# A four-convolution graph layer: column halves of the array for the 64-feature sums, three spans' tables kept in SBUF

### What is the reference?

```python
def gcn_conv(x, src, dst, W, b, n):      # src, dst include one self-loop per node
    h = x @ W
    deg = zeros(n).at[dst].add(1.0)
    dinv = rsqrt(maximum(deg, 1e-12))
    norm = dinv[src] * dinv[dst]
    return segment_sum(h[src] * norm[:, None], dst, num_segments=n) + b

h = relu(gcn_conv(x, src, dst, W1, b1, n))       # 256 -> 128 features
z = relu(gcn_conv(h, src, dst, W2, b2, n))       # 128 -> 64
h = relu(gcn_conv(z, src, dst, W3, b3, n))       # 64 -> 128
x_hat = gcn_conv(h, src, dst, W4, b4, n)         # 128 -> 256
```

### What does the change do?

The second convolution's sum already has 64 features. The third is now summed ahead of its projection as well (64 features instead of 128); its bias enters by a matmul of a row of ones, and its relu moves to the write-back. For both, in the six full spans, a step's 512 columns are split: the first 256 go to PSUM partitions 0 to 63, the last 256 to partitions 64 to 127, by two matmuls with the same weights. Scaling, bias, projection and write-back follow that layout. The tables of spans 0, 1 and 6 are loaded once, into SBUF buffers of their own, and read from there by all four convolutions; the other four spans are loaded each time as before. Weights and biases of 64 rows are loaded twice, to both halves of the partitions.

```diff
-CONVS = ((128, "L2_gnn_b1", "L2_gnn_W2", 64), (64, "L2_gnn_b2", "L2_gnn_W3", 128),
-         (128, "L2_gnn_b3", None, 128), (128, None, "L2_gnn_W4", D))
+CONVS = ((128, "L2_gnn_b1", "L2_gnn_W2", 64), (64, "L2_gnn_b2", None, 64),
+         (64, None, "L2_gnn_W3", 128), (128, None, "L2_gnn_W4", D))
+KEPT = (0, 1, 6)
...
 def gcn_dense(net, hs):
...
-    SLOTS_IN, WIDE = NT, 10
-    STEPS = SPANS * NT
+    WIDE = 10
+    HALF = SPAN // 2
+    passing = [g for g in range(SPANS) if g not in KEPT]
     SCALE, BEND, PROJECT, TAKE = 5, 6, 8, 11
+    def tiles(g):
+        return range(4 * g, min(4 * g + 4, NT))
+
+    def width(g):
+        return len(tiles(g)) * P
+
+    def halved(c, g):
+
+        return CONVS[c][0] == 64 and width(g) == SPAN
+
+    def column_of(c, g, j):
+        n_out = CONVS[c][3]
+        return j // 2 * 512 + j % 2 * n_out if halved(c, g) else j * n_out
+
     with ExitStack() as ctx:
         s = net.scope("l2d", ctx)
-        counts = [s.sb(f"counts{b}", [P, SPAN], U16) for b in range(SLOTS_IN)]
+        counts = [s.sb(f"counts{b}", [P, SPAN], U16) for b in range(NT)]
+        kept = {g: s.sb(f"kept{g}", [P, NT * width(g)], U16) for g in KEPT}
...
-        w = {n: s.sb(n, [k, a[n].shape[1]]) for n, k in (("L2_gnn_W2", P), ("L2_gnn_W3", 64), ("L2_gnn_W4", P))}
-        bias = {n: s.sb(n, [k, 1]) for n, k in (("L2_gnn_b1", P), ("L2_gnn_b2", 64), ("L2_gnn_b3", P))}
+        w = {n: s.sb(n, [P, a[n].shape[1]]) for n in ("L2_gnn_W2", "L2_gnn_W3", "L2_gnn_W4")}
+        bias = {n: s.sb(n, [P, 1]) for n in ("L2_gnn_b1", "L2_gnn_b2")}
+        third_bias = s.sb("third_bias", [P, 2 * P])
...
         def load_counts(eng, g, t, k):
+            c = k // NT // SPANS
+            if c and g in KEPT:
+                return
             first_row = eng.value_load(net.cell_row[0:1, t * SPANS + g:t * SPANS + g + 1], min_val=0, max_val=P * (ITEMS - 1))
-            if k >= SLOTS_IN:
-                wait_cast(eng, k - SLOTS_IN)
-            eng.dma_start(counts[t][:, 0:width(g)], net.counts[bass.ds(first_row, P), 0:width(g)]).then_inc(counts_loaded[t], 16)
+            before = loads(c, g) - 1
+            if before:
+                eng.wait_ge(counts_loaded[t], 16 * before)
+            order = passing.index(g) + c * len(passing) if g in passing else 0
+            if order:
+                c_last, g_last = divmod(order - 1, len(passing))
+                wait_cast(eng, (c_last * SPANS + passing[g_last]) * NT + t)
+            eng.dma_start(taken_in(g, t), net.counts[bass.ds(first_row, P), 0:width(g)]).then_inc(counts_loaded[t], 16)
+
+        def taken_in(g, t):
+            return at(kept[g], t, width(g)) if g in KEPT else counts[t][:, 0:width(g)]
+
+        def loads(c, g):
+
+            if c == 0:
+                return g + 1
+            return SPANS + (c - 1) * len(passing) + (sum(1 for n in passing if n <= g) if g in passing else 0)
...
         @block.sync
         def _(sp):
-            for n, t in list(w.items()):
-                sp.dma_start(t[:, :], a[n]).then_inc(loaded, 16)
-            for n, t in list(bias.items()):
-                sp.dma_start(t[:, :], column(a[n])).then_inc(loaded, 16)
+            for n, t in list(w.items()) + list(bias.items()):
+                rows = a[n] if n in w else column(a[n])
+                for lo in range(0, P, rows.shape[0]):
+                    sp.dma_start(t[lo:lo + rows.shape[0], :], rows).then_inc(loaded, 16)
+            for n in range(2):
+                sp.dma_start(at(third_bias, n, P), spread(a["L2_gnn_b3"])).then_inc(loaded, 16)
...
             def project(n):
                 c, g = divmod(n, SPANS)
                 k_in, _, weights, n_out = CONVS[c]
-                pe.wait_ge(bent, n + 1) if c < 3 else pe.wait_ge(span_scaled, n + 1)
+                pe.wait_ge(bent, n + 1) if c < 2 else pe.wait_ge(span_scaled, n + 1)
                 if n >= 2:
                     pe.wait_ge(taken, n - 1)
+                sums = hT[n % 2] if c < 2 else scaled[n % 2]
+                if c == 2:
+                    for h in range(2 if halved(c, g) else 1):
+                        cols = min(len(tiles(g)), 2) * n_out
+                        pe.matmul(ps_p[:, n % 2, h * 512:h * 512 + cols], net.ones[h * 64:h * 64 + 1, :],
+                                  third_bias[h * 64:h * 64 + 1, 0:cols], start=True, stop=False)
                 for j, t in enumerate(tiles(g)):
-                    out = ps_p[:, n % 2, j * n_out:(j + 1) * n_out]
+                    out = ps_p[:, n % 2, column_of(c, g, j):column_of(c, g, j) + n_out]
+                    own = slice(0, k_in)
+                    if halved(c, g):
+                        own = slice(j // 2 * k_in, (j // 2 + 1) * k_in)
+                        j %= 2
                     if weights is None:
-                        ins = pe.transpose(out, at(hT[n % 2], j, P), net.ident[:, :])
+                        ins = pe.transpose(out, sums[own, j * P:(j + 1) * P], net.ident[own, own])
                     else:
-                        ins = pe.matmul(out, at(hT[n % 2] if c < 3 else scaled[n % 2], j, P)[0:k_in, :], w[weights][:, :], start=True, stop=True)
+                        ins = pe.matmul(out, sums[own, j * P:(j + 1) * P], w[weights][own, :], start=c != 2,
+                                        stop=c != 2 or j == 1 or t == tiles(g)[-1])
                 ins.then_inc(projected, 1)
 
             def multiply(c, g, t, n, k):
@@ -3340,14 +3382,21 @@
                 if g == 0 and c and t % 4 == 0:
                     pe.wait_ge(taken, (c - 1) * SPANS + t // 4 + 1)
                 wait_cast(pe, k)
-                pe.matmul(ps[0:k_in, n % 2, 0:width(g)], lhsT, wide[k % WIDE][:, 0:width(g)], start=t == 0, stop=False)\
-                    .then_inc(multiplied, 1)
+                if halved(c, g):
+                    pe.matmul(ps[0:k_in, n % 2, 0:HALF], lhsT, wide[k % WIDE][:, 0:HALF], start=t == 0, stop=False)
+                    ins = pe.matmul(ps[k_in:P, n % 2, 0:HALF], lhsT, wide[k % WIDE][:, HALF:SPAN], start=t == 0, stop=False)
+                else:
+                    ins = pe.matmul(ps[0:k_in, n % 2, 0:width(g)], lhsT, wide[k % WIDE][:, 0:width(g)], start=t == 0, stop=False)
+                ins.then_inc(multiplied, 1)
                 if t == PROJECT and n:
                     project(n - 1)
                 if t == NT - 1:
                     for j, own in enumerate(tiles(g)):
-                        ins = pe.matmul(ps[0:k_in, n % 2, j * P:(j + 1) * P], at(hs[c % 2], own, k_in), net.ident[:, :],
-                                        start=False, stop=own == tiles(g)[-1])
+                        lo = 0
+                        if halved(c, g):
+                            lo, j = j // 2 * k_in, j % 2
+                        ins = pe.matmul(ps[lo:lo + k_in, n % 2, j * P:(j + 1) * P], at(hs[c % 2], own, k_in), net.ident[:, :],
+                                        start=False, stop=own == tiles(g)[-1] or halved(c, g) and j == 1)
                     ins.then_inc(span_summed, 1)
 
...
             def scale(n):
                 c, g = divmod(n, SPANS)
@@ -3366,9 +3415,13 @@
                 dve.wait_ge(span_summed, n + 1)
                 if n >= 2:
                     dve.wait_ge(projected, n - 1)
-                    dve.wait_ge(bent, min(n - 1, 3 * SPANS))
-                dve.tensor_tensor(scaled[n % 2][0:k_in, 0:width(g)], ps[0:k_in, n % 2, 0:width(g)],
-                                  dinv_row[0:k_in, g * SPAN:g * SPAN + width(g)], ALU.mult).then_inc(span_scaled, 1)
+                    dve.wait_ge(bent, min(n - 1, 2 * SPANS))
+                cols = HALF if halved(c, g) else width(g)
+                for h in range(2 if halved(c, g) else 1):
+                    own, first = slice(h * k_in, (h + 1) * k_in), g * SPAN + h * HALF
+                    ins = dve.tensor_tensor(scaled[n % 2][own, 0:cols], ps[own, n % 2, 0:cols],
+                                            dinv_row[own, first:first + cols], ALU.mult)
+                ins.then_inc(span_scaled, 1)
...
             def bend(n):
                 c, g = divmod(n, SPANS)
-                if c == 3:
+                if c > 1:
                     return
                 k_in, b = CONVS[c][0], CONVS[c][1]
                 act.wait_ge(span_scaled, n + 1)
                 if n >= 2:
                     act.wait_ge(projected, n - 1)
-                act.activation(hT[n % 2][0:k_in, 0:width(g)], scaled[n % 2][0:k_in, 0:width(g)], ACT.Relu, bias=bias[b][:, :])\
+                rows, cols = (2 * k_in, HALF) if halved(c, g) else (k_in, width(g))
+                act.activation(hT[n % 2][0:rows, 0:cols], scaled[n % 2][0:rows, 0:cols], ACT.Relu, bias=bias[b][0:rows, :])\
                     .then_inc(bent, 1)
...
             def take(n):
@@ -3433,16 +3487,16 @@
                 n_out = CONVS[c][3]
                 act.wait_ge(projected, n + 1)
                 for j, t in enumerate(tiles(g)):
```

(24 more changed lines are left out.)

### What does the profiler show before the change?

How to read it: one execution, slowest core, us unless ns; L and a number is a source line. 1 busy time by engine, 2 the same in 40 slices (tenths; PEclk the granted TensorE clock), 3 DMA queues, 4 the chain that set the end, 5 groups by cost and what they waited for, 6 DMA issues and landing times. The chain is left out here.

```text
span 7757.8 us, 126308 instructions
## 1 busy us (share of the span) xinstructions
PE 5643.3 (73%) x24918; PEld 4052.1 (52%) x24919; DVE 4485.6 (58%) x14221; ACT 2812.5 (36%) x7539; POOL 3770.3 (49%) x4776
## 2 busy tenths in 40 slices
PE   6660888887465867777772677774999899688665
PEld 2330555655455755556552444543444677566554
DVE  4773777776424579989985555554322211688713
ACT  0000666664113335555551111111333233477511
POOL 0677677776322057777763555554332000377412
PEclk9995899998585689999995888887999799899787
DMA  8121444444163212222223444443443000355443
GB/s 322 42 65 40 115 113 110 113 113 103 38 190 82 65 52 57 58 58 58 57 47 52 138 138 130 140 133 97 135 139 110 13 12 8 96 156 156 84 144 117
DMA packets 863433, 755.85 MB, mean 97 GB/s; under 512 B 412972, under 2 KB 759078, under 8 KB 862898
## 3 DMA queue, kind: packets, MB, share of 16 engines
q1 hardware_dynamic: 675362, 393.51, 18.3%
q0 software_dynamic: 129344, 307.12, 14.0%
q10 hardware_dynamic: 58576, 53.63, 2.0%
HBM read 541.05 MB, written 215.01 MB: 97 GB/s over the span
## 5 line engine op out<-in xcount | busy, mean ns | idle before, releaser
L968 POOL DMA_INDIRECT l3e_rows<-table,l3e_idx x440 | 426.3, 969 | 817.0 <-DVE l3e_onehot L925 690.0
L2115 POOL TENSOR_SCALAR l1f_hot_near<-l1f_row_near,l1f_near_now 128x128 bf16<-128x128 bf16 x768 | 509.0, 676 | 283.2 <-PE l1fg_ps_n L2137 271.2
L3343 PE MATMUL l2d_ps<-l2d_wide,net_work 128*128 128x512 f32 (+3 forms) x1400 | 550.7, 550 | 10.2 <-DVE l2d_wide L3387 7.7
L968 POOL DMA_INDIRECT l1e_rows<-table,l1e_idx x440 | 436.8, 993 | 197.0 <-issue 93.0
L2836 PE MATMUL l1e_ps_row<-net_ident,l1e_logit 128*128 128x128 f32 x1760 | 313.3, 329 | 294.9 <-DVE l1e_logit L3024 281.4
L968 POOL DMA_INDIRECT l0e_rows<-table,l0e_idx x440 | 426.5, 969 | 147.5 <-issue 133.8
L1199 PE MATMUL l0e_ps_w<-l0e_wf,l0e_hidT 128*128 128x256 f32 x1760 | 470.2, 427 | 3.3 <-DVE l0e_hidT L1140 3.3
L2892 ACT ACTIVATE l1e_weighted<-l1e_rows,l1e_power 128x64 f32<-128x64 f32 x1760 | 463.0, 334 | 14.7 <-ACT l1e_power L2883 7.3
L746 POOL DMA_INDIRECT records_by_src<-l0n_rec_src,l0n_pos_at_src x390 | 395.3, 1013 | 134.4 <-issue 109.0
L1199 PEld LDWEIGHTS l0e_ps_w<-l0e_wf,l0e_hidT 128*128 128x128 f32 x1760 | 368.9, 215 | 159.7 <-issue 98.8
L2836 PEld LDWEIGHTS l1e_ps_row<-net_ident,l1e_logit 128*128 128x128 f32 x1760 | 245.1, 167 | 366.3 <-issue 305.2
(11 more groups left out here) (730 smaller groups left out, 15086.6 us busy)
## 6 DMA issues: line engine op xcount, KB each, us to landing
counts<-l1f_total ACTq DMA_DIRECT2D x384, 128.0 KB, 3.6
l2d_counts<-counts SPq DMA_DIRECT2D x312, 128.0 KB, 2.6
l2d_counts<-counts POOLq DMA_DIRECT2D x288, 128.0 KB, 3.0
l1fg_w_in<-in_L_ffn_W SPq DMA_DIRECT2D x32, 1024.0 KB
l1fg_w_out<-in_L_ffn_W SPq DMA_DIRECT2D x32, 1024.0 KB
records_by_dst<-l0n_blank_dst SPq DMA_DIRECT2D x1, 32560.0 KB
l3e_rec<-records_by_dst SPq DMA_DIRECT2D x110, 296.0 KB
l0e_rec_dst<-in_edge_attr SPq DMA_DIRECT2D x110, 192.0 KB
```

The costliest lines, as they stand in the source:

```text
L968: pool.indirect_dma_start(at(self.rows[b], k, self.width), None, self.table, bass.IndirectOffsetOnAxis(self.idx[b][:, k:k + 1], 0)).then_i ...
L2115: ins = pool.tensor_scalar(at(self.hot_near[u % self.HOTS], m, P), self.row_near[:, :], at(self.near_now[b], u * 2 + m, 1), None, ALU.is_e ...
L3343: pe.matmul(ps[0:k_in, n % 2, 0:width(g)], lhsT, wide[k % WIDE][:, 0:width(g)], start=t == 0, stop=False)\
```

### How fast was the old version?

| | before |
|---|---|
| median of 3 runs | 7753.49 us (7748.2 to 7756.11) |
| the profiled execution's own time | 7759.28 us |
| its span in the profile | 7757.8 us |
| mean granted TensorE clock, share of full | 0.854 |
| TensorE matmul busy, whole span | 5643.3 us (73%) |
| the four convolutions, first to last matmul of line 3343 | 5401.4 to 6001.3 us of the span |

### What was expected?

The prediction took TensorE to bound the second and third convolution. From 7753 us it took 105 us for shorter steps and added 5 us for late loads and extra bias matmuls: 7653 us, range 7620 to 7770.

### Faster or slower?

The edit saved 1.7% of the run time.

| | before | after |
|---|---|---|
| median of the comparison | 7754.8 us (4 runs) | 7624.45 us (4 runs, 7614.99 to 7629.23) |
| the profiled execution's own time and its span | 7759.28, 7757.8 us | 7629.23, 7627.1 us |
| the four convolutions, first to last matmul of the steps | 5401.4 to 6001.3 us | 5397.8 to 5869.8 us |

The ratio of after to before is 0.9832, with a 95% interval of 0.9815 to 0.9849: about 130 us less. The convolutions take 472 us instead of 600, which is 128 us less; so nothing of note was won or lost outside them.

What follows compares the result with a forecast made beforehand.

Steps and rivals of the forecast that it cites:

- What bounds the stretch: Second and third convolution: TensorE is the limit, busy 149.7 and 148.8 of 150 us; VectorE and ScalarE work 38 to 61.
- The time of a step: Split steps of the second and third convolution: four 256-column records with weight loads take 0.52 us instead of 0.87.
- The term for the steps: Second and third convolution: 300 split steps, each 0.35 us shorter, take 105 us off the kernel.
- The casts keep up: Casts feeding the split steps: ScalarE needs 0.63 us and VectorE 0.43 us for every second step, so they keep pace.
- The loads: Count loads in the split convolutions: DMA share near 0.8, lowered by kept spans; 5 us added for lateness and bias matmuls.
- The other side: Split steps: halves do not overlap for 32-bit data, 0.93 us a step, kernel 7776 us; slower by over 0.2%: chance 0.17.

### Why was the prediction right in its mechanism and short in its size?

The main cause of the measured outcome is that two 32-bit matmuls of 64 features, written to PSUM partitions 0 to 63 and 64 to 127, run at the same time. A step (one block of 128 source nodes by 512 destination nodes) of the second and third convolution fell from 0.86 to 0.43 us, 300 steps by 0.43 us are 129 us, and the median fell by 130 us (7754.8 to 7624.45). With the split taken back alone, and the kept tables and the third convolution's 64-feature sum left in, the kernel took 7762.78 us; with the step cut into the same two pieces but both on one half of the array it took 7763.45 us. So it is neither the narrower matmul nor the tables by themselves, but the second half of the array. Splitting the second convolution alone gave 7698.22 us, about half of the gain.

What bounds the stretch: right. The prediction said that TensorE sets the pace of the two convolutions, with the other engines at 38 to 61 of 150 us. After the change it is busy for 77.1 and 78.4 us of 79, at the full clock. The Trainium skill, page "TensorEngine Tiling (Array Packing)", section "Theoretical Speedup", puts the speedup of a dimension of 64 or less at up to 2x. This case's trace agrees: 0.86 against 0.43 us a step.

The time of a step: too long, and this is the step that missed. The prediction took 0.52 us instead of the floor of 0.44 (half of the step before), because it read from the trace before that the own term's short matmuls with their weight loads follow each other at 0.13 us, and it counted four such places a step. That reading divides the length of the group of eight, 1.04 us from 5673.20, by eight. The length runs on behind the start of the next matmul, which stands in the same timeline:

```profile
5674.08 7.89 PE L3343 MATMUL l2d_ps<-l2d_wide,net_work 128*64 128x512 f32 x18
```

From start to start the eight take 0.88 us, 0.11 us each, although a weight load of theirs lasts 0.14 us: the loads overlap even on one half of the array. Four places at 0.11 us are 0.44 us, so the trace before held no sign of a step longer than the floor. On two halves the places are also taken in pairs: the loads of the two halves start 0.01 us apart, and a pair of records of 256 columns starts every 0.21 us. The term for the steps came to 105 us and measured about 129; the forecast of 7653 us was 29 us too high, and the time lay 4 us above the lower end of the range.

The casts keep up: right. The weight loads of the split steps waited for a cast for 8.7 us in all over the two convolutions.

The loads: 5 us was put aside for late loads and the bias matmuls, on the ground that the kept tables take the traffic down. With the tables, VectorE waited 14.5 us for loads in the split steps, and TensorE only the 8.7 us above for casts. The bias matmuls took 0.63 us in each of six full spans, about 4 us, but the own terms, which the sum left out, gave back 0.44 us in each of twelve, about 5 us; so nothing was left of the 5 us. The prediction reckoned the limit of the loads as DMA engine share (0.8 for all spans), and that was the wrong limit; that the loads stayed a small term was in part luck. Without kept tables the kernel took 7666.98 us, 42.5 us more, at an engine share of only 0.70. With no table kept and each load's address a constant, the engines moved 259 GB/s in a window at a share of 0.83 and the kernel took 7627.49 us. What binds without the kept tables is thus the issue of the loads with an address read into a register ahead of each: with it GpSimd issues one load per 1.22 us, for every second step, against 0.86 us that two steps now take. The 25 loads of a span of destination nodes are 12 of GpSimd, 14.6 us, and 13 of SyncE, about 14.3 us (it issued 18 in 19.84 us in that run); after the change all but one of the twelve full spans took TensorE 11.6 to 13.3 us. By this estimate either queue alone is too slow for it; neither was tried alone. The two convolutions have fourteen spans, at 14.6 us 205 us, and took 206 us in that run (5556.0 to 5762.2 us).

The other side, slower at 7776 us: the mechanism (no overlap of the halves for 32-bit data) did not come about with the change. Where a run forced it by putting both pieces on one half, a step took 0.86 us and not the 0.93 that the prediction reckoned for it from the same 0.13 us: a short matmul of 128 columns takes 0.11 us, a quarter of the 0.43 of one of 512, so there is nothing extra to pay.

### What carries over to other kernels?

Where a matmul has 64 output rows and TensorE is the limit, cut its moving columns in two and write the second part to partitions 64 to 127: here that halved the step, at full 32-bit precision and with each part's weights loaded on its own. Read the pace of pipelined instructions from start to start, up to the start of what comes next, and not from the length of a group. Before halving a step, check every supplier at the new pace, and check the issue of a load (its register reads included) by its cadence in the timeline, not only the share of the DMA engines. Tables that fit in SBUF take loads off a queue as well as bytes off the engines; here the loads left out were what mattered, since with constant addresses the kernel was as fast without the tables.

### What did the runs show of the hardware?

- Two matmul streams on the two column halves cost nothing for each other: 0.21 us for a pair of 256-column records, and 0.43 us for two of them in a row on one half.
- Weight loads of 64 columns (0.14 us) for the two halves start 0.01 us apart and overlap. On one half they overlap too: the short matmuls of the own term, each with a load, start 0.11 us apart in the kernel before.
- Reading an address into a register ahead of a load made GpSimd's issue 1.22 us instead of 0.54 (six loads in 3.26 us with constant addresses). The Trainium skill, page "DMA: Bandwidth & Descriptors", section "Issuing engines are not separate DMA queues", says that issuing from several engines saves only the sequencer's time for it, "which is usually small relative to the DMA itself". In these runs it was not small: a load landed in 2.8 us (median), and two queues at 1.1 to 1.2 us a load, with the DMA engines at 0.70, cost 42.5 us.
